# Four seams of a long kernel: expert weights awaited one by one, mask rows on ScalarE, the last sums added to x by group, the output stored by group

**Trace summary.** One profiled execution on the slowest core, in us unless ns is written; L12 is line 12 of the kernel. 1 busy time (PEld: TensorE's weight loads), 2 busy tenths in 40 slices (PEclk: granted clock), 3 DMA queues, 4 the chain that ended last, 5 costly groups with the idle time before them and its releaser, 6 DMA issues. The chain is left out here.

```text
span 7044.2 us, 186826 instructions
## 1 busy us (share of the span) xinstructions
PE 5944.6 (84%) x79053; PEld 4331.6 (61%) x79068; DVE 4754.9 (68%) x16855; ACT 2772.1 (39%) x4942; POOL 1040.2 (15%) x1032
## 2 busy tenths in 40 slices
PE   4454558898888788888889979999999999999996
PEld 3343446666666567777767756666666666666665
DVE  6776974545447766666654478677687686876875
ACT  2121224444441521111111135656556555565563
POOL 1213532212120010000000021111211111112101
PEclk7666779999989955555579989999999999999998
DMA  1000000000000000000010000000000000000000
GB/s 36 1 0 3 1 31 1 1 1 1 1 1 5 6 3 3 3 3 3 3 25 1 1 21 2 2 12 2 11 2 2 11 2 8 6 2 7 2 2 16
DMA packets 59216, 43.41 MB, mean 6 GB/s; under 512 B 21577, under 2 KB 54157, under 8 KB 58259
## 3 DMA queue, kind: packets, MB, share of 16 engines
q1 hardware_dynamic: 49849, 26.26, 1.4%
q10 hardware_dynamic: 8538, 5.27, 0.3%
HBM read 29.42 MB, written 2.10 MB: 4 GB/s over the span
## 5 line engine op out<-in xcount | busy, mean ns | idle before, releaser
L291 DVE TENSOR_REDUCE peak<-ps 128x8 f32<-128x1024 f32 (+1 forms) x832 | 816.8, 1023 | 263.3 <-PE ps L192 263.2
L335 ACT ACTIVATE e<-ps,H_lowT_s 128x1024 f32<-128x1024 f32 x384 | 406.6, 1110 | 228.1 <-PE ps L212 228.1
L212 PE MATMUL ps<-H_qr,H_km 32*128 32x128 f32 (+1 forms) x12288 | 482.5, 271 | 0.0
L212 PEld LDWEIGHTS ps<-H_qr,H_km 32*128 32x128 f32 (+1 forms) x12288 | 468.7, 165 | 16.6 <-issue 2.0
L335 ACT ACTIVATE e<-ps,H_lowT_c 77x1024 f32<-77x1024 f32 x384 | 405.2, 1104 | 156.8 <-PE ps L212 156.8
L243 PEld LDWEIGHTS ps<-e,H_vt 128*32 128x32 f32 (+1 forms) x12288 | 313.8, 109 | 241.9 <-ACT e L335 129.4
L2508 POOL TENSOR_TENSOR H_rstd<-H_veps,neghalf 128x4 f32<-128x4 f32 (+1 forms) x148 | 161.9, 1094 | 1862.5 <-DVE H_veps L2504 1862.5
L243 PE MATMUL ps<-e,H_vt 128*32 128x128 f32 (+1 forms) x12288 | 418.0, 276 | 19.8 <-DVE xs L311 10.8
L192 PE MATMUL ps<-H_km,H_qr 32*128 32x512 f32 (+1 forms) x3072 | 391.2, 529 | 0.0
L2199 ACT ACTIVATE F_rz<-F_gsum 128x32 f32<-128x32 f32 x256 | 58.7, 229 | 824.0 <-DVE F_gsum L2144 824.0
L304 DVE TENSOR_TENSOR shift<-ps,own_row 128x512 bf16<-128x512 f32 x416 | 287.3, 691 | 97.7 <-PE ps L198 91.8
(11 more groups left out here) (633 smaller groups left out, 13906.6 us busy)
## 6 DMA issues: line engine op xcount, KB each, us to landing
H_f<-in_L_xcond_f_w SPq DMA_DIRECT2D x12, 256.0 KB
H_nw<-in_L_xcond_n_w SPq DMA_DIRECT2D x18, 128.0 KB, 2.2
A_cond<-in_cond ACTq DMA_DIRECT2D x1, 2048.0 KB, 11.8
G_w<-in_L_ffn_w SPq DMA_DIRECT2D x8, 256.0 KB
G_w<-in_L_ffn_w ACTq DMA_DIRECT2D x8, 256.0 KB, 8.2
out_x<-x_all SPq DMA_DIRECT2D x1, 2048.0 KB, 8.7
ctx_rows<-in_ctx SPq DMA_DIRECT2D x1, 1232.0 KB
D_wq<-in_L_xcond_attn_wq SPq DMA_DIRECT2D x2, 512.0 KB
```

The lines of the kernel that those rows point to most:

```text
L212: return nc.tensor.matmul(ps[0:keys, bank(r), s * S:(s + 1) * S], km_of(u)[rows(r), s, :], q_of(u)[rows(r), :], start=False, stop=True, sk ...
L291: last = nc.vector.tensor_reduce(peak[:, HL * half:HL * (half + 1)], view, AX.X, ALU.max, negate=True)
L335: nc.scalar.activation(e[0:keys, half, :], ps[0:keys, AGAIN[half]:AGAIN[half] + 2, :].rearrange("p b t -> p (b t)"), ACT.Exp, bias=low(u) ...
```

**Starting point.**

| what | us |
|---|---|
| median of three runs | 7038.27 |
| the profiled execution: its own time | 7045.99 |
| its span | 7044.2 |
| TensorE busy | 5944.6 (84%) |
| VectorE busy | 4754.9 (68%) |
| ScalarE busy | 2772.1 (39%) |
| GpSimd busy | 1040.2 (15%) |
| mean granted clock of TensorE (share of full speed) | 0.86 |
| one power of 4 columns on GpSimd (mean) | 1.02 |
| the last DMA issue of the expert load, on SyncE's queue: start, length | 3591.44, 0.54 |
| VectorE's first instruction after that block: start | 3597.65 |

**Reference program.**

```python
x = x + moe(layernorm(x))        # L2_ffn: 8 experts 128 -> 512 -> 128, the top 2 of a gate
x = x + layers(layernorm(x))     # L3_xcond: 6 layers of self-attention, cross-attention, feed-forward
x = x + ternary(layernorm(x))    # L3_ffn: 128 -> 512 -> 128, weights in {-1, 0, 1}

# moe, for every token t:
h1  = relu(einsum('th,ehf->etf', xt, w1) + b1[:, None, :])
out = einsum('eth,te->th', einsum('etf,efh->eth', h1, w2) + b2[:, None, :], mask)

# layers: y starts as layernorm(x), and each layer normalises y again
for i in range(6):
    y = y + attention(adaln(y), masked by src_mask) @ so_w[i].T
    y = y + attention(adaln(y), context, masked by ctx_mask) @ co_w[i].T
    y = y + (gelu(adaln(y) @ f1_w[i].T + f1_b[i]) @ f2_w[i].T + f2_b[i])
```

**Change tried.** Expert stage: each expert's first and second weights have a semaphore of their own. The load block issues all the transfers but waits only for the gate's weights; TensorE waits for an expert's weights where it first uses them, in the first group of batches. First block of the layers: the four instructions that turn mask bytes into rows of 0 and -1e30 move from VectorE to ScalarE, and the second half of the row statistics of `y`, with its power on GpSimd, is cut in two pieces, of 12 batches and of 4. End of the layers: in the last layer `x = x + y` is done by group ahead of the wait for the feed-forward, and the feed-forward's sums are then added to `x` straight from PSUM; statistics and powers of `y` after the last layer, the block that added `y` to `x` and one `rest()` are gone. Output: SyncE stores each group of four batches when its last addition is done, in the block that computes it; the last block, which stored all of it, is gone.

```diff
+        first_loaded = [ctx.enter_context(nc.semaphore(f"expert_first_loaded_{x}")) for x in range(EXPERTS)]
+        second_loaded = [ctx.enter_context(nc.semaphore(f"expert_second_loaded_{x}")) for x in range(EXPERTS)]
...
                         for x in range(EXPERTS):
-                            sp.dma_start(w1[:, x, :], dram["L2_ffn_w1"][x]).then_inc(sem["loaded"], 16)
-                            sp.dma_start(b1[:, x, :], dram["L2_ffn_b1"][x].rearrange("(c p) -> p c", p=D), allow_slow_non_contiguous=True).then_inc(sem["loaded"], 16)
-                        sp.wait_ge(sem["loaded"], 16 * (1 + 2 * EXPERTS))
+                            sp.dma_start(w1[:, x, :], dram["L2_ffn_w1"][x]).then_inc(first_loaded[x], 16)
+                            sp.dma_start(b1[:, x, :], dram["L2_ffn_b1"][x].rearrange("(c p) -> p c", p=D), allow_slow_non_contiguous=True).then_inc(first_loaded[x], 16)
+                        sp.wait_ge(sem["loaded"], 16)
...
-                            act.dma_start(w2[:, x], dram["L2_ffn_w2"][x].rearrange("(c p) n -> p c n", p=D), allow_slow_non_contiguous=True).then_inc(sem["small_q"], 16)
-                        act.wait_ge(sem["small_q"], 16 * EXPERTS)
+                            act.dma_start(w2[:, x], dram["L2_ffn_w2"][x].rearrange("(c p) n -> p c n", p=D), allow_slow_non_contiguous=True).then_inc(second_loaded[x], 16)
...
+                            if g == 0:
+                                pe.wait_ge(first_loaded[x], 32)
...
+                            if g == 0:
+                                pe.wait_ge(second_loaded[x], 16)
...
                     PARTS = [slice(0, B // 2), slice(B // 2, B)]
+                    PIECES = [[slice(0, B // 2)], [slice(B // 2, B - U), slice(B - U, B)]]
...
                             step(last)
-                            step(row_statistics(lambda u: y_all[:, u, :], range(part.start, part.stop)))
-                            row_moments(step, part)
-                        dve.wait_ge(sem["loaded"], 112)
-                        nc.vector.tensor_scalar(lowT_s[:], turned_s[:].bitcast(U8), MASKED, None, ALU.mult)
-                        nc.vector.tensor_scalar(lowT_c[:], turned_c[:].bitcast(U8), MASKED, None, ALU.mult)
-                        nc.vector.tensor_scalar(low_s[:], mask_s.bitcast(U8), MASKED, None, ALU.mult)
-                        nc.vector.tensor_scalar(low_c[:], mask_c.bitcast(U8), MASKED, None, ALU.mult)
+                            for piece in PIECES[i]:
+                                step(row_statistics(lambda u: y_all[:, u, :], range(piece.start, piece.stop)))
+                                row_moments(step, piece)
+
+                    @block.scalar
+                    def _(act):
+                        act.wait_ge(sem["loaded"], 112)
+                        nc.scalar.activation(lowT_s[:], turned_s[:].bitcast(U8), ACT.Copy, scale=MASKED)
+                        nc.scalar.activation(lowT_c[:], turned_c[:].bitcast(U8), ACT.Copy, scale=MASKED)
+                        nc.scalar.activation(low_s[:], mask_s.bitcast(U8), ACT.Copy, scale=MASKED)
+                        nc.scalar.activation(low_c[:], mask_c.bitcast(U8), ACT.Copy, scale=MASKED)
...
-                        for r in range(4):
-                            row_deviations(pool, r, PARTS[r % 2])
+                        for r, part in enumerate(PARTS + PIECES[0] + PIECES[1]):
+                            row_deviations(pool, r, part)
...
                                 normalise(*after(r, g, 2))
+                                if l + 1 == LAYERS:
+                                    step(nc.vector.tensor_tensor(x_all[:, group(g), :], x_all[:, group(g), :], y_all[:, group(g), :], ALU.add))
+                                    dve.wait_ge(sem["ffn_done"], NG * l + g + 1)
+                                    nc.vector.tensor_tensor(x_all[:, group(g), :], x_all[:, group(g), :], per(6 + g % 2), ALU.add).then_inc(sem["ffn_added"], 1)
+                                    continue
...
-                            for g in range(NG):
-                                row_deviations(pool, NG * (r + 1) + g, group(g))
-                rest()
-
-                with nc.Block() as block:
-                    @block.vector
-                    def _(dve):
-                        nc.vector.tensor_tensor(x_all[:], x_all[:], y_all[:], ALU.add)
+                            if l + 1 < LAYERS:
+                                for g in range(NG):
+                                    row_deviations(pool, NG * (r + 1) + g, group(g))
                 rest()
...
+                    @block.sync
+                    def _(sp):
+                        rows_out = out.rearrange("b t d -> t b d")
+                        for g in range(NG):
+                            sp.wait_ge(sem["mix_added"], g + 1)
+                            sp.dma_start(rows_out[:, g * U:(g + 1) * U, :], x_all[:, g * U:(g + 1) * U, :]).then_inc(sem["stored"], 16)
+                        sp.wait_ge(sem["stored"], 16 * NG)
...
-        with nc.Block() as block:
-            @block.sync
-            def _(sp):
-                sp.dma_start(out.rearrange("b t d -> t b d"), x_all[:]).then_inc(sem["stored"], 16)
-                sp.wait_ge(sem["stored"], 16)
```

**Forecast.** At four seams TensorE stands idle, so each gain is how far the block's last finisher moves. The gains 4.8, 4.2, 7.8 and 6.9 sum to 23.7 us, all on the path: 7038.3 - 23.7 = 7014.6 us, range 7007 to 7022.

**After the run.** The kernel needs nearly the same time, 0.29% less.

The changed kernel took 7022.31 us, the median of eight runs (7019.89 to 7027.3). The kernel before took 7041.5 us in the same series, the median of eight runs (7034.73 to 7049.09). The ratio is 0.9971 with a 95% interval from 0.9961 to 0.998, so the change is faster by 0.29%. On 7041.5 us the interval means a gain between 14.1 and 27.5 us.

What follows compares the result with a forecast made beforehand.

Steps and rivals of the forecast that it cites:

- Expert weights: Expert load block: SyncE's queue wait for the last transfer goes, its last issue still ends the block; gain 4.8 us.
- Mask rows: Layers' first block: masks on ScalarE and the power cut let GpSimd's last power end earlier; gain 4.2 us.
- The two ends that the prediction names for GpSimd: Layers' first block: GpSimd expected to end near 4107.1 instead of 4111.4.
- End of the layers: Layers to next stage: statistics, power, the 4.42 us addition and one barrier go, about 0.75 us stays; gain 7.8 us.
- Output: Kernel end: a last store of 256 KB takes some 2.4 us and starts 0.6 us earlier; gain 6.9 us.
- estimated split of the 8.7 us: Output: 2048 KB took 8.7 us to land, of which 7.2 us are estimated to grow with size.
- The prediction's strongest rival: Behind three seams: TensorE at lower clock some 20 us longer, about 10 us each, about 7040 us; within 0.2%: 0.07.

**Why the prediction was right, and where a term was off.**

**The main cause.** The kernel became faster because at four seams the engine or queue that ended a block last now ends earlier, and TensorE, which stands idle there, starts that much earlier; at the last seam it is the program that ends earlier. The two traces show it seam by seam: the expert load block is 4.54 us shorter, the layers' first block 4.19 us, the end of the layers 7.80 us and the end of the kernel 6.40 us, 22.93 us in all. Measured were 19.2 us between the medians (7041.5 and 7022.31 us), with a ratio of 0.9971 and an interval that allows 14.1 to 27.5 us. Forecast were 23.7 us and a time of 7014.6 us. The time measured lies 0.3 us above the upper end of the stated range, 7022; the kernel before had itself moved from 7038.3 to 7041.5 us in the longer series. Of the 4.5 us by which the measured gain is short of the forecast, the four seams explain 0.8; the other 3.7 lie within the interval, which holds the seams' 22.93 us too.

**Expert weights: forecast 4.8 us, measured 4.54.** The step was that only the queue's wait for its last transfer goes, because the queue must still issue all the transfers. That is what the rows show: the last issue ended 13.03 us after the block's start before and 13.23 us after, and in the changed kernel VectorE went on 0.93 us later. The slightly slower issue is most of the missing quarter of a microsecond. That the weights would be there in time also held: in seven profiles, five with the new waits and two without them, the expert stage's main block takes 480.3 to 481.8 us, and 471.7 to 471.8 us in each when its first sixteen matmuls on expert weights are taken out. In the block's first 20 us TensorE was busy for the same 18.14 us before and after the change, so the new waits added no idle time there.

**Mask rows: forecast 4.2 us, measured 4.19.** The step was that VectorE's mask instructions had stretched GpSimd's power. (The two ends that the prediction names for GpSimd, 4111.4 and 4107.1, lie 4.3 apart; counted from the block's start, its end came 4.18 us earlier.) With the masks put back on VectorE and all else as changed, GpSimd's two powers took 5.89 us instead of 3.24, and the block 32.56 us instead of 29.68. With the masks on ScalarE and the power not cut, the power took 2.90 us and the block 30.39 us. So the masks' place is worth 2.9 to 3.5 us and the cut 0.7 to 1.3, by which of the two is taken first. Before the change the two large mask instructions stood beside the power, and sixteen normalisations beside the earlier power that took 2.93 us:

```profile
4087.35 4.19 DVE L2511 TENSOR_SCALAR H_y<-x_all,H_mv,H_rstd 128x128 f32<-128x128 f32 x16
...
4104.98 2.28 DVE L2567 TENSOR_SCALAR H_low_s<-H_qr 128x4096 bf16<-128x4096 uint8 x1
4107.18 1.43 DVE L2568 TENSOR_SCALAR H_low_c<-H_kr 128x2464 bf16<-128x2464 uint8 x1
```

So it is these mask instructions that stretch a power, and not just any VectorE instruction. The page "SBUF — State Buffer" of the Trainium skill, section "SBUF: two separate sides", says that VectorE and GpSimd share a pair of ports, and that when VectorE uses both its ports, or has two inputs in SBUF while GpSimd reads there, whichever starts first holds the pair for its whole instruction while the other stands still. The trace agrees that GpSimd stands still: the power beside the two mask instructions, 2.28 and 1.43 us, grew by 6.39 - 2.93 = 3.46 us, nearly their whole length. It does not agree that the start decides: with the masks back on VectorE, a power of 12 columns that had started 1.39 us ahead of the first large mask instruction took 5.07 us instead of 2.27, and the mask instructions kept their 2.28 and 1.43 us. That the ports are the reason is not shown by a run.

**End of the layers: forecast 7.8 us, measured 7.80.** Sum, statistics, power, barrier, addition and barrier stood in one chain. With the addition back in a block of its own, and the statistics and powers still out, the stretch from the last sum to the next stage took 6.61 us, against 9.25 before and 1.45 changed. So the own block was worth 5.16 us and the statistics and powers 2.64.

**Output: forecast 6.9 us, measured 6.40.** This term was mis-sized. The last store of 256 KB took 2.3 us, near the 2.4 us forecast from an estimated split of the 8.7 us. But the prediction counted the barrier between last addition and store as gone, 0.6 us, and it only moved. The store's issue and SyncE's wait for its landing, first before and then after:

```profile
7035.14 0.39 SPq L3242 DMA_DIRECT2D out_x<-x_all  x1
...
SPq L3239 <- DMA out_x<-x_all: 8.3, 1, 8.3
```

```profile
7016.75 0.37 SPq L3240 DMA_DIRECT2D out_x<-x_all  x1
...
SPq L3124 <- DMA out_x<-x_all: 1.9, 1, 1.9
```

The last store did start 0.69 us earlier behind the last addition. But the end of the program came 0.37 us after the landing before, and 1.08 us after it in the changed kernel, since the block that stores is now followed by the barrier that used to stand ahead of the store. Nor do the stores disturb the stage that they run beside: with the store by group as the only change, the last stage took 119.53 us, no more than the 121.25 us of before, and in four variants of the changed kernel that left its last stage alone it took 119.22 to 119.38 us.

**The sum.** The prediction added four gains and left the rest of the kernel to the width of its range. The rest moves by as much as a seam. In the two profiles the main blocks behind the seams took 3.76 us more after the change, and the unchanged code ahead of them 4.93 us less. Eight profiles, of the two kernels and of six variants, show how much the rest scatters: the code ahead of the expert stage, the same in all, took 3574.02 to 3588.28 us; the layers' main block with the same code took 2790.96 us in one execution and 2800.54 us in another; the last stage took 119.2 to 122.4 us. In the expert stage the scatter is wholly the first sixteen matmuls on expert weights, which run while TensorE's clock rises from its lower to its full level. They took 8.56 to 10.04 us in seven of the profiles. In the eighth, where matmuls of constants kept TensorE busy up to them, the granted clock of the block's first 20 us was 1.00 instead of the changed kernel's 0.73 and the 0.79 of before, the sixteen took 7.11 us, and the main block 477.89 us. The page "TensorE: Matmul & The Clock Gate" of the Trainium skill, section "What's actually happening", says that how many matmuls a kernel runs at the lower clock varies from run to run, with the gate's phase at its start. The trace agrees, by the 8.56 to 10.04 us for the same sixteen. For the layers' main block and the last stage the same cause is likely, but no run here held the clock up through them, so there it is inferred. The traces fit it: the granted clock was at its lower level for 36.3 us of the layers' main block in the execution of 2790.96 us and for 62.9 us in that of 2800.54 us. In the last stage, from 20 to 60 us behind its first statistics, it was 0.87 in the three executions of 120.19 to 122.40 us and 0.91 in the five of 119.22 to 119.53 us.

**The way to the other side.** The prediction's strongest rival was a TensorE left at its lower clock some 20 us longer behind three seams, 10 us each time. (Three times 10 us would have been 30, more than the sum, and 7044.6 us rather than the 7040 it names.) It didn't come. The sixteen matmuls of the expert stage took 1.15 us longer than before, 10.04 against 8.89, and the first eight matmuls of the last stage 0.64 us longer, 6.74 against 6.10. In the layers the granted clock of the first 40 us behind the seam was 0.88 before and 0.90 after. Four variants with the same last stage took 5.52 to 5.65 us for its first eight, so the 6.74 us belong to that execution and not to the change. A cost of a microsecond in the expert stage isn't ruled out: with the new load block, unfilled, the sixteen took 10.04, 10.03, 9.92 and 8.56 us, with the old one 8.89 and 8.93. One of 10 us is.

**What to carry to other kernels.**

At a seam, ask which engine or queue ends the block last, and take the gain as the distance to the next one that ends: removing a wait for a transfer gives only the time up to the queue's own last issue. A cheap elementwise instruction on VectorE can be the price of a GpSimd instruction beside it; read the duration of the GpSimd instruction with and without that neighbour. When a gain of a few tenths of a per cent is spread over seams, compare stretch by stretch, because a single total moved by as much in code that nobody touched.

**What was not expected of the hardware.**

The same code ahead of the expert stage took between 3574.02 and 3588.28 us in eight profiles, 14 us, which is more than any single seam gave. TensorE's granted clock was at its lower level for 1877.3 us of that stretch in the shortest execution and for 1925.1 us in the longest.

Two variants in which matmuls of constants, read by nobody, filled TensorE's idle time in the expert stage's load block had a longer load block, 15.87 and 15.48 us, where the changed kernel and the three other variants with its load block took 13.95 to 14.27. In both, one early issue on SyncE's queue was long:

```profile
3580.88 2.49 SPq L2257 DMA_DIRECT2D G_w<-in_L_ffn_w  x1
```

```profile
3589.64 2.36 SPq L2257 DMA_DIRECT2D G_w<-in_L_ffn_w  x1
```

The same issue took 0.50 us in the changed kernel. Why a busy TensorE goes with it wasn't tried.

A filled load block doesn't by itself hold the clock up. In a variant that filled the load blocks of the expert stage, the layers and the last stage in this way, TensorE was idle for 2.29 us after the filling in the layers' first block, and then did the small matmuls of the conditions:

```profile
4105.90 2.66 PE L2662 MATMUL ps<-condT,H_nw 128*128 128x32 f32 x12 [2.29 <-PEq L83]
...
4111.13 2.08 PE L2672 MATMUL ps<-xnT,H_q_w 128*128 128x512 f32 x2
...
4116.32 1.02 PE L2672 MATMUL ps<-xnT,H_ks_w 128*128 128x512 f32 x2
```

The pairs of 512 columns took 2.08 us at first and 1.02 us five microseconds later: the lower clock had come back in spite of some 26 us of filling. The granted clock was 1.00 from 4075 to 4105 and 0.50 from 4110 to 4116.
